# A two-layer graph network: edge weights of layer 0 added to the attention in row layout, loops written out, setup inside the first step

### What does this kernel compute?

```python
# layer 0
dots = where(m2, q @ k.T * 64 ** -0.5, -big)
attn = softmax(dots) * 0.33
attn = attn + 0.33 * adj + 0.33 * exp(-adj)       # both under the mask m2
x = layernorm(x + concat_heads(attn @ v) @ W_out + b_out)
# layer 1
Xw = x @ Wv + bv
e = leaky_relu((Xw @ aw[:d])[None, :] + (Xw @ aw[d:])[:, None] + ab)
alpha = adj * exp(e);  T = alpha / (alpha.sum(-1) + 1e-12)
H = x @ Wk[0] + (T @ x) @ Wk[1] + (T @ T @ x) @ Wk[2] + bk.sum(0)
x = layernorm(x + relu(H))
```

### What does the change do?

1. The edge term of layer 0 is no longer multiplied with mixed values. It is loaded in row layout too (`adj_row`, one load per graph), `edge_exp` (ScalarE), `edge_sum` (GpSimd) and `edge_mask` (VectorE) make `edge_row` of it, and VectorE adds it to each unit's probabilities in the instruction that normalizes them. The jobs `mixed_value`, `adj_product`, `edge_split` and `keep_mask` are gone, and so is GpSimd's normalization.
2. ScalarE evicts all transposes, of even and odd units.
3. The output weights are scaled by 0.33 as before; the splits of the weights are jobs of the steps before the first and of the first (`split_weights`, `setup`). The weights come in another layout from the host: query, key and value apart, Wv transposed, the mask by columns.
4. The loops over steps 2 to 14 are written out. x is loaded straight into `mix`. The lists of slots are new.

```diff
-    (8.25, "query", 2), (11.75, "mixed_value", 0), (12, "key", 2), (14.75, "mixed_value", 1),
...
-    (4, "adj_product", 0), (5, "adj_product", 1), (6.25, "adj_product", 2), (6.25, "out_product", 0),
-    (6.5, "adj_product", 3), (6.5, "out_product", 1), (10.5, "x1_transpose", 0), (10.75, "x1_transpose", 1),
+    (6.5, "out_product", 0), (6.5, "out_product", 1), (10, "x1_transpose", 0), (10.25, "x1_transpose", 1),
...
+LAYER0_SIDE = [
+    (0, "edge_sum", 2), (2, "edge_exp", 2), (4, "edge_exp", 3), (4, "edge_mask", 2), (5, "edge_sum", 3),
+    (5, "edge_mask", 3), (16, "head_split", 0), (23, "head_split", 1), (30, "head_split", 2),
+    (31, "keep_value", 0)]
 NEXT_SIDE = [
+    (20, "x_split", 0), (24, "x_split", 1), (25, "edge_sum", 0), (25, "edge_sum", 1), (27, "edge_exp", 0),
+    (30, "edge_exp", 1), (31, "edge_mask", 0), (31, "edge_mask", 1)]
...
+FIRST_JOBS = [
+    (2, "att_product", 0)]
+FIRST_SIDE = [
+    (7, "setup_out", 0), (7, "setup_hop12", 0), (9, "setup_hop0", 0), (9, "setup_hop12", 1),
+    (13, "setup_hop0", 1), (16, "setup_out", 1), (17, "setup_out", 2), (22, "setup_out", 3)]
...
 # TensorE
-                elif name == "mixed_value":
-                    for half in range(2):
-                        rows = tile(2 * index + half)
-                        last = split_product(b[:, half * D:(half + 1) * D],
-                                             [(x_hi[:, t, rows], x_lo[:, t, rows], wmix_hi[:, t, :], wmix_lo[:, t, :])
-                                              for t in range(KT)])
-                elif name == "adj_product":
...
-                    last = split_product(b[:, 0:D], [(edge_hi[:, j, tile(index)], edge_lo[:, j, tile(index)],
-                                                      mixed_hi[:, j, :], mixed_lo[:, j, :]) for j in range(NT)], ready)
...
-                (turned_odd if u % 2 else turned_even).wait(pe, s, u // 2, back=back)
+                turned_written.wait(pe, s, u - 1, back=back)
...
 # ScalarE
-                nc.scalar.activation(turned[:, 0, :, i * P:(i + 1) * P],
-                                     turned_bank[0][:, :].rearrange("p (j i) -> p j i", j=NT),
-                                     ACT.Copy).then_inc(turned_even.sem, 1)
+                nc.scalar.activation(turned[:, u % 2, :, i * P:(i + 1) * P],
+                                     turned_bank[u % 2][:, :].rearrange("p (j i) -> p j i", j=NT),
+                                     ACT.Copy).then_inc(turned_written.sem, 1)
...
+                elif name == "edge_exp":
+                    g = s if index >= NT // 2 else s + 1
+                    adj_row_loaded.wait(act, g, 1, 16)
+                    if g > 0:
+                        probs_written.wait(act, g, UNITS - 2 * NT + 2 * index + 2, back=1)
+                    nc.scalar.activation(edge_row[:, index, :], adj_row[:, index, :], ACT.Exp, scale=-1.0
                                          ).then_inc(edge_exp_written.sem, 1)
...
 # VectorE
-            def invert_sum(s, back, u):
-                i = u % NT
+            def add_edges(s, back, u):
+
+                i, tile = u % NT, row_tile(u)
                 exp_written.wait(dve, s, u + 1, back=back)
                 nc.vector.reciprocal(row_inv[:, i:i + 1], row_sum[:, i:i + 1]).then_inc(inv_written.sem, 1)
-
-            def take_turned(s, back, u):
...
-                nc.vector.tensor_copy(turned[:, 1, :, i * P:(i + 1) * P],
-                                      turned_bank[1][:, :].rearrange("p (j i) -> p j i", j=NT)
-                                      ).then_inc(turned_odd.sem, 1)
+                inv_written.wait(dve, s, u + 1, back=back)
+                if u < 2 * NT:
+                    edge_written.wait(dve, s, tile + 1, back=back)
+                nc.vector.scalar_tensor_tensor(
+                    out=probs[:, u % BUFS, :], in0=probs[:, u % BUFS, :], scalar=row_inv[:, i:i + 1],
+                    in1=edge_row[:, tile, :], op0=ALU.mult, op1=ALU.add).then_inc(probs_written.sem, 1)
...
+                elif name == "edge_mask":
+                    g = s if index >= NT // 2 else s + 1
+                    edge_summed.wait(dve, g, index + 1)
+                    mask_loaded.wait(dve, g, 1, 16)
+                    nc.vector.scalar_tensor_tensor(
+                        out=edge_row[:, index, :], in0=edge_row[:, index, :],
+                        scalar=mask_col[:, g * NT + index:g * NT + index + 1], in1=mask_in[:, :],
+                        op0=ALU.mult, op1=ALU.mult).then_inc(edge_written.sem, 1)
...
 # every engine
-            with dve.Fori(2, B - 1) as s:
+            for s in range(2, B - 1):
                 step(s, FULL)
...
 # GpSimd
-            def normalize(s, back, u):
-
-                i = u % NT
-                inv_written.wait(pool, s, u + 1, back=back)
-                nc.gpsimd.tensor_tensor(probs[:, u % BUFS, :], probs[:, u % BUFS, :],
-                                        row_inv[:, i:i + 1].broadcast_to([P, N]), ALU.mult
-                                        ).then_inc(probs_written.sem, 1)
-
...
+                        elif name == "edge_sum":
+                            g = s if index >= NT // 2 else s + 1
+                            tile = edge_row[:, index, :]
+                            edge_exp_written.wait(pool, g, index + 1)
+                            nc.gpsimd.tensor_tensor(tile, tile, adj_row[:, index, :], ALU.add
+                                                    ).then_inc(edge_summed.sem, 1)
```

More of the change, by code:

```diff
@@ L90, in __init__ @@
         side = ((LAYER0_SIDE if layer0 else []) + (LAYER1_SIDE if layer1 else []) +
-                (NEXT_SIDE if following else []))
+                (NEXT_SIDE if following else []) + (FIRST_SIDE if first else []))
         self.jobs = sorted(jobs, key=lambda j: j[0])
@@ L103, in __init__, with follow @@
         self.split = {j: n for n, j in enumerate(split)}
+        setup = [j for slot in SLOTS for j in self.side[slot] if j[0] in SETUPS]
+        self.setup = {j: n for n, j in enumerate(setup)}
+    def follow(self, previous):
+        self.previous = previous
+        self.offset = previous.offset + len(previous.jobs) if previous else 0
+        self.bank = {j[1:]: (n + self.offset) % RING for n, j in enumerate(self.jobs)}
     def unit(self, slot, lag):
@@ L110, in unit @@
         return (1, slot - lag + len(SLOTS)) if self.layer1 else None
-FULL = Plan(True, True, True, 0)
-SECOND = Plan(True, True, True, 0)
-assert len(FULL.jobs) % RING == 0
[L116 to L121, removed]
+BEFORE = Plan(False, False, True)
+FIRST = Plan(True, False, True, first=True)
+SECOND = Plan(True, True, True)
+FULL = Plan(True, True, True)
+FINAL = Plan(True, True, False)
+LAST = Plan(False, True, False)
+BEFORE.follow(None)
+FIRST.follow(BEFORE)
+SECOND.follow(FIRST)
+FULL.follow(SECOND)
+FINAL.follow(FULL)
+LAST.follow(FINAL)
+assert len(FULL.jobs) % RING == 0
+FULL.previous = FULL
 class Signal:
@@ L320, in graph_layers @@
         mask_read = every("mask_read", 1)
+        adj_row_loaded = every("adj_row_loaded", 1)
         row_masks_written = every("row_masks_written", 1)
@@ L337, in graph_layers @@
         edge_written = every("edge_written", NT)
-        adj_part_written = every("adj_part_written", NT)
+        edge_summed = every("edge_summed", NT)
         mix_written = every("mix_written", 2)
@@ L362, in graph_layers @@
         out_stored = every("out_stored", 1)
-        wqkv_loaded = sem("wqkv_loaded")
-        wk_loaded = sem("wk_loaded")
+        att_read = Signal(sem("att_read"), 0, 1, 0, 0, B - 1)
+        qkv_loaded = [sem(f"qkv_loaded{i}") for i in range(3)]
+        hops_loaded = sem("hops_loaded")
         small_loaded = sem("small_loaded")
-        wout_loaded = sem("wout_loaded")
-        wv_loaded = sem("wv_loaded")
-        mask_rows_loaded = sem("mask_rows_loaded")
+        raw_out_loaded = sem("raw_out_loaded")
+        raw_v_loaded = sem("raw_v_loaded")
+        mask_cols_loaded = sem("mask_cols_loaded")
+        bk_loaded = sem("bk_loaded")
+        b_out_loaded = sem("b_out_loaded")
         const_written = sem("const_written")
         ident_written = sem("ident_written")
[L373 to L376, removed]
+        qkv_high = sem("qkv_high")
+        qkv_split = sem("qkv_split")
+        setup_high = sem("setup_high")
+        setup_split = sem("setup_split")
+        constants = sem("constants")
         def f32(t):
@@ L385, in _, with load_x_turned @@
         def _(sp):
[L386 to L392, removed]
+            def load_x_turned(s):
+                if s > 0:
+                    job_done.wait(sp, s - 1, 0)
+                sp.dma_start(x_turned[:, :, :], x_t[bass.ds(s, 1)].rearrange("b (t p) n -> p (b t) n", p=P)
+                             ).then_inc(x_turned_loaded.sem, 16)
@@ new lines, in load_mask, with load_adj_rows @@
+            def load_mask(s):
+                if s > 0:
+                    mask_read.wait(sp, s - 1, 1)
```

(162 more changed lines are left out.)

343 lines of the change are left out of this document (99 added, 244 removed), and 8 rows, old and new, of the table LAYER1_JOBS.

### What did one profiled run look like?

One profiled execution on the slowest core, in us unless ns is written; L12 is line 12 of the kernel. 1 busy time (PEld: TensorE's weight loads), 2 busy tenths in 40 slices (PEclk: granted clock), 3 DMA queues, 4 the chain that ended last, 5 costly groups with the idle time before them and its releaser, 6 DMA issues.

```text
span 1717.3 us, 35995 instructions
## 1 busy us (share of the span) xinstructions
PE 1619.0 (94%) x11241; PEld 1264.5 (74%) x11241; DVE 1160.5 (68%) x3787; ACT 1019.6 (59%) x2309; POOL 957.4 (56%) x902
## 2 busy tenths in 40 slices
PE   2889999999999999999999999999999999999976
PEld 2658777787777778777777777777777777877765
DVE  4565857678586776858677585776767576785744
ACT  2565747557575755757566575755657475575732
POOL 0455746647474564747456474754657466474732
PEclk8999999999999999999999999999999999999988
DMA  3010101000010100001010010101001010000000
GB/s 112 18 35 1 52 13 52 14 26 25 13 51 13 44 19 26 25 13 51 13 38 25 12 39 13 51 13 32 31 1 51 13 51 13 26 25 14 26 13 13
DMA packets 36070, 47.71 MB, mean 28 GB/s; under 512 B 3200, under 2 KB 23296, under 8 KB 35968
## 3 DMA queue, kind: packets, MB, share of 16 engines
q1 hardware_dynamic: 35968, 46.68, 8.6%
HBM read 38.28 MB, written 8.39 MB: 27 GB/s over the span
## 4 chain that ended last, share of the span: by engine, by line
PE 36%; issue 26%; POOL 22%; DVE 12%; ACT 2%; POOLq 0%; SPq 0%; DVEq 0%; DMA 0%; ACTq 0%
POOL probs L1076 10%; PE job_bank L469 8%; PE job_bank L470 7%; PE job_bank L471 7%; PE out_bank L655 4%; PE turned_bank L631 4%; POOL edge_lo L1104 4%; PE score_bank L621 4%; POOL edge L1108 4%; POOL mix L1086 2%; DVE y L1025 2%; DVE turned L932 2%; DVE y L1019 2%; POOL rstd L1067 2%; DVE stats L970 1%
## 5 line engine op out<-in xcount | busy, mean ns | idle before, releaser
L1076 POOL TENSOR_TENSOR probs<-probs,row_inv 128x512 f32<-128x512 f32 x512 | 539.2, 1055 | 610.8 <-DVE row_inv L926 609.4
L918 DVE CUSTOM_DVE_ANT_0 probs<-score_bank,column_bias,row_neg_scale 128x512 f32<-128x512 f32 x512 | 381.8, 746 | 236.1 <-issue 203.2
L790 ACT ACTIVATE probs<-probs,exp_bias 128x512 f32<-128x512 f32 x512 | 371.1, 725 | 224.0 <-DVE exp_bias L918 223.1
L631 PE MATMUL turned_bank<-ident,probs 128*128 128x128 f32 x2048 | 292.6, 275 | 25.6 <-POOL probs L1076 22.6
L798 ACT ACTIVATE turned<-turned_bank 128x512 f32<-128x512 f32 x256 | 153.4, 599 | 249.9 <-PE turned_bank L631 249.7
L631 PEld LDWEIGHTS turned_bank<-ident,probs 128*128 128x128 f32 x2048 | 235.8, 141 | 68.6 <-POOL probs L1076 43.4
L655 PE MATMUL out_bank<-turned,value 128*64 128x256 f32 x1536 | 187.9, 387 | 0.0
L1104 POOL TENSOR_TENSOR edge_lo<-edge,edge_hi 128x512 fp32r<-128x512 f32 x128 | 177.6, 1394 | 0.6 <-ACT edge_hi L766 0.6
L932 DVE COPY turned<-turned_bank 128x512 f32<-128x512 f32 x256 | 172.8, 675 | 1.7 <-PE turned_bank L631 1.7
L469 PE MATMUL job_bank<-hop_hi,edge_hi 128*128 128x256 f32 (+1 forms) x512 | 150.9, 295 | 9.5 <-POOL edge_lo L1104 7.9
L471 PE MATMUL job_bank<-hop_hi,edge_lo 128*128 128x256 f32 (+1 forms) x512 | 144.8, 283 | 0.0
(11 more groups left out here) (157 smaller groups left out, 3824.0 us busy)
## 6 DMA issues: line engine op xcount, KB each, us to landing
adj_t<-in_adj_t_dram SPq DMA_DIRECT2D x64, 256.0 KB, 2.6
x_turned<-in_x_t_dram SPq DMA_DIRECT2D x16, 512.0 KB, 3.6
x_in<-in_x_dram SPq DMA_DIRECT2D x16, 512.0 KB, 4.5
out_dram<-y SPq DMA_DIRECT2D x16, 512.0 KB, 3.5
mask_in<-in_nodemask_dram SPq DMA_DIRECT2D x16, 64.0 KB, 4.0
adj_t<-in_L_gnn_W_qkv_dram SPq DMA_DIRECT2D x1, 768.0 KB, 4.5
probs<-in_L_gnn_W_qkv_dram SPq DMA_DIRECT2D x1, 768.0 KB, 5.9
edge<-in_L_gnn_Wk_dram SPq DMA_DIRECT2D x2, 384.0 KB, 7.7
```

What stands on the lines that cost most here:

```text
L631: last = nc.tensor.transpose(turned_bank[u % 2][:, tile(j)], probs[:, u % BUFS, tile(j)], ident[:, :])
L790: nc.scalar.activation(half, half, ACT.Exp, bias=exp_bias[:, u % 2:u % 2 + 1], scale=-1.0, accum_out=row_sum[:, i:i + 1]).then_inc(exp_wri ...
L918: nc.vector.tensor_tensor_reduce(out=probs[:, u % BUFS, :], in0=score_bank[u % 2][:, :], in1=column_bias[:, :], scale=row_neg_scale[:, i:i ...
L1076: nc.gpsimd.tensor_tensor(probs[:, u % BUFS, :], probs[:, u % BUFS, :], row_inv[:, i:i + 1].broadcast_to([P, N]), ALU.mult).then_inc(probs ...
```

### What were the times without the change?

| what | value |
|---|---|
| median of three runs | 1716.88 us (1715.86 to 1717.58) |
| profiled execution, its own time | 1719.0 us |
| its span in the profile | 1717.3 us |
| TensorE matmuls, busy | 1619.0 us, 94% |
| VectorE, busy | 1160.5 us, 68% |
| ScalarE, busy | 1019.6 us, 59% |
| GpSimd, busy | 957.4 us, 56% |
| TensorE busy in 0 to 20 us, 20 to 40 us | 3.09 us, 7.03 us |
| TensorE busy in 900 to 1010 us (110 us) | 108.22 us |
| VectorE busy in 900 to 1010 us | 77.67 us |
| mean granted TensorE clock | 0.987 |

### Did it help?

Change in run time: -4.3%.

| | before | after |
|---|---|---|
| median | 1717.23 us (1715.86 to 1718.24) | 1645.66 us (1640.66 to 1647.85) |
| ratio, with its 95% interval | | 0.9574 (0.9555 to 0.9594) |
| span of the profiled execution | 1717.3 us | 1638.9 us |
| first `column_bias` | 48.0 us | 23.8 us |
| from it to the second (the first step has no layer 1) | 78.2 us | 80.4 us |

A forecast was written before the change was run, and what follows sets the result against it. The prediction took TensorE to bound the kernel where the change acts, with VectorE close to it afterwards. It summed setup, 16 graphs and tail as 25 + 16 x 93.5 + 70 = 1591 us and predicted 1590 us, range 1550 to 1650.

The forecast's parts named there:

- TensorE gives 72 x 0.12 = 8.6 us per graph: 24 `wmix` and 48 `mixed` products dropped per graph, 0.12 us each, leaving about 91 us of TensorE per graph.
- The new VectorE instruction costs 0.65 us: 32 `scalar_tensor_tensor` per graph, estimated at 0.65 us with GpSimd relieved, against 0.93 us before: 21 us per graph.
- 0.4 us of unexplained gap ahead of the custom instruction stays, 12.7 us per graph: On VectorE, idle time ahead of each custom instruction, added to its busy time to make 94 us per graph.
- 81 and 13: VectorE per graph: busy time rising from 72.5 to about 81 us, plus 12.7 us of gaps.
- A step of the kernel before takes 99.8 us: One graph, from one `column_bias` to the next, (1544.7 - 48.0)/15 = 99.8 us; forecast 93.5 us, 6.3 us saved.
- Setup: first `column_bias` at 25 us: Setup moves into the first step, so the first `column_bias` comes at 25 us instead of 48.0, 23 saved.
- The end, behind the last `column_bias`, saves 3 us beside the shorter step: The tail behind the last step, 73 us, loses its adjacency products, some 3 us, leaving 70 us.
- The strongest way to the other side: New instruction stays at 0.93 us with waits; VectorE needs 106 us per graph, 1791 us total; slower had chance 0.05.

### Why was the prediction right, and too large?

The forecast was 1590 us (1550 to 1650), the measured time 1645.7 us. The direction and the exchange were right: TensorE gives back products, VectorE pays, the setup ahead of the first graph shrinks. The gain was 72 us instead of 127. The time lies 4 us below the upper bound, and luck has a part in that: 11.6 us of the gain come from writing out the loops, which no term of the sum held. Without them the time would be some 1657 us, outside the range (an estimate, 1645.7 + 11.6, which takes the two to add up).

**Where the gain comes from.** The profiled execution of the changed kernel is the fastest of its four, so its span fell by 78.4 us where the medians differ by 71.6. With the loops of the kernel before written out, and nothing else changed, the span fell by 11.4 us. The rest is the difference between that run and the changed kernel, both without loops. Steps are counted here from one `column_bias` to the next, VectorE's first instruction for a graph. 24.2 us came ahead of the first one (47.9 to 23.8 us), 34 us in fourteen steps (100.5 to 98.1 us each), 9 us behind the last one, and 0.4 us were lost in the first step.

**The main cause of the small gain: VectorE took TensorE's place as the limit of the step.** VectorE's busy time rose from 1160.5 to 1382.1 us. When its new instruction ran on half the columns, the time fell to 1598.5 us. When GpSimd's operations were cut to 16 columns, so that they hardly held up VectorE's, it fell to 1585.1 us. When VectorE evicted half of the transposes again, it rose to 1769.8 us. When 64 of TensorE's products per graph were left out instead, where VectorE is busiest, it did not fall: 1650.9 us. TensorE's waits for VectorE then rose by 5.4 us per step, more than the 4.7 us of busy time that had gone. VectorE is not alone in the step, though: 7.3 us less of its work with half the columns shortened a step by 2.5 us only.

Term by term:

- *TensorE gives 72 x 0.12 = 8.6 us per graph, and those count in full.* TensorE's busy time per step fell by 6.3 us, from 99.5 to 93.3, where about 91 us had been forecast. That they count in full was wrong. With 64 of the 72 products left out of the kernel before and nothing else changed, the time fell by 36 us only, 1717 to 1681 us, 2.4 us per step where 7.7 us were taken away. The products had filled waits for other engines: without them TensorE's waits rose by 2.3 us per step. The forecast read the kernel as bound by TensorE from a stretch around 910 us where products follow each other 0.12 us apart; in the same view the chain runs almost wholly through GpSimd from 899.9 to 909.6 us, and the page of the kernel before gives TensorE only 36% of the chain that ended last:

```profile
PE 36%; issue 26%; POOL 22%; DVE 12%; ACT 2%; POOLq 0%; SPq 0%; DVEq 0%; DMA 0%; ACTq 0%
```

- *The new VectorE instruction costs 0.65 us.* This is the term that was mis-sized most. It takes 0.752 us when alone, and 0.885 us on average, 7.5 us more per graph than forecast. Relief of GpSimd does not help enough: of its 23 us that are left per step, 9.0 fall in one stretch of 12.1 us in which VectorE is busy 11.7. The Trainium skill, "SBUF — State Buffer", section "SBUF: two separate sides", calls the port that the two share an exclusive lock, taken for a whole instruction; it names VectorE's instructions with two inputs in SBUF against a GpSimd instruction that reads SBUF. This case agrees: a VectorE instruction begun at 902.39 us, while GpSimd's sum ran, ended 0.55 us after that had ended at 903.16 us, and with GpSimd's work made small the mean fell to 0.762 us. In that run the step was 94.1 us; the forecast had 93.5.
- *0.4 us of unexplained gap ahead of the custom instruction stays, 12.7 us per graph.* Wrong as a fixed cost. The part that the profile labels "issue" fell from 203 to 74 us in total when VectorE had more to do, and rose to 265 us in the kernel before with its loops written out, though that was faster. Such idle time can be filled, and was no term for a sum; what it waits for is open. Taken together VectorE is busy 85.9 us per step, with 12 us idle, where 81 and 13 had been put.
- *A step of the kernel before takes 99.8 us.* This was an average over fifteen intervals, of which the first, without layer 1, took 78.2 us; the others took 101.3 us. For the changed kernel the forecast gave the first step 93.5 us like the others, where it took 80.4. Over fourteen steps the real step was 4.6 us longer than forecast, 64 us in all, and the first step was 13 us shorter, which happened to take a fifth of the first error away.
- *Setup: first `column_bias` at 25 us.* It came at 23.8 us. *The end, behind the last `column_bias`, saves 3 us beside the shorter step.* From the last `column_bias` to the end it was 161.9 us, where 93.5 + 70 = 163.5 us had been forecast.
- *The loops* were not in the sum. Written out alone they gave 11.6 us of 1717 us. This could be read ahead: in the kernel before, VectorE sat idle 25.2 us in 12 pieces ahead of `column_bias`, the first instruction of a step, 2.1 us at each turn, with nothing that released it. The Trainium skill, "Runtime: NRT & Kernel Launch", section "Instruction fetch mechanics", says that a taken branch to far code makes the engine wait for its instructions. The gap at the turn and its absence without loops agree; whether fetching or the arithmetic on the loop's register is the cause, no run tells apart.

The strongest way to the other side was that the new instruction costs 0.93 us and the time is 1791 us. It was nearly right on the duration (0.885 us) and wrong on the rest: it kept the 12.7 us of gaps as a fixed cost on top and came to 106 us per step, where 98.1 were measured.

Open stays how much of the 34 us in the steps is owed to the new lists of slots, which no run separated from the rest, and how much of the changes in step time goes through TensorE's granted clock.

### What carries over to other kernels?

Before work is moved from a full engine to a second one, add up the second engine's busy time in a real middle step, not over an average that contains short first steps, and give the new instruction the longest duration that a like instruction shows, with the waits that it has beside another engine's work. To know what a microsecond of a "98% busy" TensorE is worth, leave a piece of its work out and time it: here it was worth 0.3 us in the kernel before, and nothing in the changed one. When VectorE is the limit, look at what it waits for inside its own instructions: here shortening GpSimd's work was worth 61 us, halving the columns of VectorE's own new instruction 47.

### What did the runs show of the hardware?

- VectorE's `scalar_tensor_tensor` of 128x512 float32 with two inputs in SBUF took 0.75 us alone and up to 1.85 us beside GpSimd's work, in one case ending 0.55 us after GpSimd's instruction did. With GpSimd's instructions cut to 16 columns the mean of the 512 fell from 0.885 to 0.762 us. Whether GpSimd is held up in turn was not taken apart.
- A turn of the loops on five engines left VectorE idle for 2.15 us and cost 0.83 us per step; with them written out fourteen steps took between 100.47 and 100.52 us.
- When TensorE had less to do or had to wait longer, its granted clock was lower. With 64 products per graph fewer in the changed kernel it was 0.955 instead of 0.976, and the time 5 us longer; with half of the evictions on VectorE, and TensorE waiting for them, it was 0.960. In the kernel before, with as many left out, most steps showed 0.98 and took 99.0 to 99.6 us, those at 1.00 took 97.9 to 98.0 us. A stretch at 0.81 or 0.98 is a mixture of the two levels, 1.2 and 2.4 GHz.
